# Local attention layers: scaling the rotated queries in two halves, the second behind the moments of the MLP's norm

**Trace summary.** How to read it: one execution, slowest core, us unless ns; L and a number is a source line. 1 busy time by engine, 2 the same in 40 slices (tenths; PEclk the granted TensorE clock), 3 DMA queues, 4 the chain that set the end, 5 groups by cost and what they waited for, 6 DMA issues and landing times. The chain is left out here.

```text
span 740.8 us, 18448 instructions; the slowest of 8 cores (728.0 to 740.8 us)
## 1 busy us (share of the span) xinstructions
PE 613.2 (83%) x7452; PEld 392.5 (53%) x7452; DVE 501.9 (68%) x1015; ACT 411.9 (56%) x796; POOL 330.7 (45%) x262
## 2 busy tenths in 40 slices
PE   5289898889999998974888887888888888898784
PEld 2044454435555575732556665656665566565564
DVE  4965444485665432545888887888988878888842
ACT  3313123178678842232667776776777777777641
POOL 1243212221211001037767775676777666775601
PEclk9679989999999999986999999999999999999956
DMA  8006000072202000042161153225115322111110
GB/s 265 28 2 209 1 0 1 0 213 56 57 12 47 1 2 0 1 138 76 41 197 44 48 151 115 59 53 188 45 48 151 109 60 59 48 46 48 44 38 11
DMA packets 18756, 50.23 MB, mean 68 GB/s; under 512 B 5680, under 2 KB 6704, under 8 KB 17520
## 3 DMA queue, kind: packets, MB, share of 16 engines
q1 hardware_dynamic: 17952, 34.62, 17.3%
q10 hardware_dynamic: 720, 14.44, 5.7%
HBM read 27.22 MB, written 0.20 MB: 37 GB/s over the span
## 5 line engine op out<-in xcount | busy, mean ns | idle before, releaser
L1716 PE MATMUL banks<-lay_weights,lay_xT 128*128 128x512 f32 x216 | 114.8, 618 | 2.2 <-ACT lay_xT L1816 2.2
L2047 POOL TENSOR_TENSOR lay_rnorm<-lay_norm,constants_sb 128x16 f32<-128x16 f32 x36 | 111.4, 3095 | 1.5
L2030 POOL TENSOR_TENSOR lay_turned<-lay_raw,lay_table 128x1024 f32<-128x1024 f32 x36 | 85.5, 2376 | 53.0 <-ACT lay_raw L1824 48.2
L1824 ACT ACTIVATE lay_raw<-banks 128x512 f32<-128x512 f32 x72 | 42.7, 596 | 52.4 <-PE banks L1716 48.3
L99 POOL TENSOR_SCALAR norm_veps<-norm_moments 128x2 f32<-128x2 f32 x20 | 4.5, 223 | 149.8 <-DVE norm_moments L528 125.7
L1722 PE MATMUL banks<-constants_sb,lay_qk 128*128 128x128 f32 x288 | 46.4, 286 | 16.5 <-DVE lay_qk L1916 16.5
L1158 DVE TENSOR_REDUCE att_max<-banks 128x1 f32<-128x384 f32 (+3 forms) x48 | 28.9, 603 | 40.5 <-PE banks L1033 39.6
L1916 DVE TENSOR_TENSOR lay_qk<-lay_qk,lay_rnorm 128x1024 f32<-128x1024 f32 x36 | 48.5, 1347 | 7.1 <-DVE lay_x_mlp L1938 3.6
L1032 PE MATMUL banks<-att_qk 64*128 64x128 f32 (+3 forms) x128 | 51.4, 481 | 0.8 <-ACT att_qk L1103 0.8
L1722 PEld LDWEIGHTS banks<-constants_sb,lay_qk 128*128 128x128 f32 x288 | 35.1, 150 | 31.0 <-issue 20.9
L1788 PE MATMUL banks<-lay_probT,lay_v_blocks 64*64 64x32 f32 x2304 | 42.6, 223 | 8.5 <-DVE lay_scores L1982 5.3
(11 more groups left out here) (330 smaller groups left out, 1399.1 us busy)
## 6 DMA issues: line engine op xcount, KB each, us to landing
lay_v_blocks<-lay_v SPq DMA_DIRECT2D x276, 64.0 KB, 2.0
lay_weights<-layers ACTq DMA_DIRECT2D x5, 2820.0 KB, 12.6
weights_later_sb<-weights_later SPq DMA_DIRECT2D x1, 3787.5 KB, 14.8
att_qk<-att_rotated SPq DMA_DIRECT2D x54, 64.0 KB, 2.0
lay_weights<-layers SPq DMA_DIRECT2D x1, 2820.0 KB, 14.5
weights_sb<-weights SPq DMA_DIRECT2D x1, 2636.5 KB, 15.3
early_sb<-early SPq DMA_DIRECT2D x1, 1592.0 KB, 19.5
weights_sb<-weights SPq DMA_DIRECT2D x1, 617.0 KB, 8.1
```

The costliest lines, as they stand in the source:

```text
L1716: mm = e.matmul(out[:], lb.xT[:, at(n) * P:(at(n) + 1) * P], W(n, "qkv")[:, 512 * c:512 * (c + 1)], start=True, stop=True)
L1824: e.activation(lb.raw[:, o:o + 512], src[:], ACT.Copy).then_inc(read_signal(slot), 1)
L2030: e.tensor_tensor(halves(lb.part[:, part_of[what]]), halves(lb.raw[:, part_of[what]])[:, :, ::-1], sin.unsqueeze(1).to_broadcast([P, H7, 2 ...
L2047: e.tensor_tensor(lb.rn[:, k, h], lb.norm2[:, k, h], half.to_broadcast([P, H7]), ALU.pow).then_inc(s[f"rnorm_ready_{what}"], 1)
```

**Old kernel.**

| what | value |
|---|---|
| time, median of 3 runs | 740.97 us (738.1 to 774.63) |
| the profiled execution: its time | 742.76 us |
| its span, slowest core (4) | 740.8 us (cores: 728.0 to 740.8) |
| TensorE matmul busy | 613.2 us (83%) |
| VectorE busy | 501.9 us (68%) |
| ScalarE busy | 411.9 us (56%) |
| GpSimd busy | 330.7 us (45%) |
| VectorE in the 60 us from 500 to 560 | 50.76 us busy |
| TensorE in the same 60 us | 51.30 us busy, granted clock 1.00 |

**Reference program.**

```python
def attn_layer(x, Wqkv, qs, ksc, Wo):
    b, n, _ = x.shape
    qkv = x @ Wqkv
    q, k, v = jnp.split(qkv, 3, -1)
    ...
    q = l2norm(q) * qs
    k = l2norm(k) * ksc
    freqs, scale = rotary_tables(n)
    cos, sin = (jnp.cos(freqs), jnp.sin(freqs))
    q = q * cos * scale + rotate_half(q) * sin * scale
    inv = 1.0 / scale
    k = k * cos * inv + rotate_half(k) * sin * inv
    out = local_attention(q, k, v)
    out = out.transpose(0, 2, 1, 3).reshape(b, n, INNER)
    return out @ Wo
def ffn_layer(x, g, bln, W1, b1, W2, b2):
    mu = x.mean(-1, keepdims=True)
    var = ((x - mu) ** 2).mean(-1, keepdims=True)
    xn = (x - mu) / jnp.sqrt(var + 1e-05) * g + bln
    hg = xn @ W1 + b1
    a, gate = jnp.split(hg, 2, -1)
    return a * jax.nn.gelu(gate, approximate=False) @ W2 + b2
for i in range(DEPTH):
    x = attn_layer(shift_tokens(x), Wqkv[i], q_scale[i], k_scale[i], Wo[i]) + x
    x = ffn_layer(shift_tokens(x), ln_g[i], ln_b[i], W1[i], b1[i], W2[i], b2[i]) + x
```

**Patch.**

`scale_q`, one product of 128 x 1024 elements, becomes `scale_q0` and `scale_q1`, each of eight heads (128 x 512). The first stands where the whole stood, the second behind the moments of tile n-1 and before its normalization. Each half of the query transposes waits for its own half. The keys' product stays whole.

```diff
     "vector": (
-        "M1:-1 squares_q:0 D1:-1 N1:-1 straight_q:0 add_q:0 value:-2 straight_k:0 mlp:-2 add_k:0 scale_k:0 out:-1 scale_q:0 "
-        "shift:-1 moments:-1 normalize:-1 M0:0 squares_k:1 D0:0 N0:0"
+        "M1:-1 squares_q:0 D1:-1 N1:-1 straight_q:0 add_q:0 value:-2 straight_k:0 mlp:-2 add_k:0 scale_k:0 out:-1 scale_q0:0 "
+        "shift:-1 moments:-1 scale_q1:0 normalize:-1 M0:0 squares_k:1 D0:0 N0:0"
     ),
...
                 elif what in ("qT", "kT"):
-                    if SLOT[what, i, n] < SLOT[what, 1 - i, n]:
-                        e.wait_ge(s[f"normed_{what[0]}"], n + 1)
+                    if what == "qT":
+                        e.wait_ge(s["normed_q"], NU * n + i + 1)
+                    elif SLOT[what, i, n] < SLOT[what, 1 - i, n]:
+                        e.wait_ge(s["normed_k"], n + 1)
...
-            def scale(what, n):
+            def scale(what, i, n):
                 e.wait_ge(s[f"rotated_{what}"], n + 1)
                 e.wait_ge(s[f"rnorm_ready_{what}"], n + 1)
-                qk = heads(lb.qk[:, part_of[what]])
-                e.tensor_tensor(qk, qk, lb.rn[:, n % NORM_BUFFERS, heads_of[what]].unsqueeze(2).to_broadcast([P, H7, DK7]),
-                                ALU.mult).then_inc(s[f"normed_{what}"], 1)
+                first, count = (0, H7) if what == "k" else (i * UNIT, UNIT)
+                qk = heads(lb.qk[:, part_of[what]])[:, first:first + count]
+                rn = lb.rn[:, n % NORM_BUFFERS, heads_of[what]][:, first:first + count]
+                e.tensor_tensor(qk, qk, rn.unsqueeze(2).to_broadcast([P, count, DK7]), ALU.mult).then_inc(s[f"normed_{what}"], 1)
```

More of the change, by code:

```diff
@@ L2003, in _ @@
             e.tensor_copy(lb.mask[:].rearrange("p a k -> p (a k)"), late["band_masks"]).then_inc(s["constants_ready"], 1)
-            own = {"straight": straight, "squares": squares, "add": add, "scale": scale}
+            own = {"straight": straight, "squares": squares, "add": add}
             for what, i, n in work_of("vector"):
@@ L2011, in _ @@
                     divide(NU * n + i)
+                elif what[:-2] == "scale":
+                    scale(what[-1], i, n)
                 elif what[:-2] in own:
```

**Forecast.** The prediction saw the last stage bound by a chain alternating between vector and tensor engine with little slack; 0.47 us in 17 tiles gave 8 us, 741 - 8 = 733 us, 8 times in 10 between 728 and 739.

**Effect.** Change in run time: +3.9%.

The kernel after takes 770.15 us (median of 10 runs) against 742.06 us for the kernel before (10 runs): the ratio is 1.0394, with a 95% interval of 1.0368 to 1.042. It is 28 us slower, where 8 us less had been forecast.

A forecast was written before the change was run, and what follows sets the result against it.

The forecast's parts named there:

- a gain of 0.47 us in each of 17 tiles: Last stage: earlier transposes, scores and maxima save 0.47 us a tile, 8 us in sum; the transposes' wait caps it near 11 us.
- The transposes of the first eight query heads: On the tensor engine: released after the product's first half, they move up about 0.55 us, with the keys' transposes as new limit.
- the scores to move up by 0.45 to 0.5 us: Scalar copy, scores and maxima follow the earlier transposes, less a little for the projection in between: 0.45 to 0.5 us.
- the transposes' wait: Tensor engine's wait for the queries' product in the last stage: 18 times, 11.3 us in total, capping the gain near 11 us.
- The extra instruction: Vector engine: two halves of 0.69 us against 1.22 us cost 0.16 us more, which falls into idle time.
- The normalization was to move by only about 0.25 us: The reciprocal root before it moves only about 0.25 us, since GpSimd works on the table until 558.07.
- "Nothing is added elsewhere": Last stage: the extra 0.16 us falls into idle time and no other cost arises.
- the normalization done ahead of the new maxima: Vector engine: with the root moved by about 0.25 us, the normalization still comes before the earlier maxima.
- The way to end slower that was named: Something else holds the maxima, and 18 extra instructions of 0.16 us on the busiest chain cost 3 us: 744 us.

**Why the prediction was wrong.**

The prediction took the change as a gain of 0.47 us in each of 17 tiles and forecast 733 us; the kernel took 770.15 us instead of 742.06 us.

**The main cause.** GpSimd's rotation product of the next tile's keys now starts just ahead of a half of the MLP's normalization, and VectorE's small operation, two inputs of which lie in SBUF, stands still until GpSimd's product of 2.35 us has ended: 2.45 us instead of 0.28 us, in 15 of 18 tiles. With nothing changed but a wait that keeps GpSimd's product behind the normalization, the normalization takes 0.28 us in every tile and a tile takes 20.4 us instead of 22.9 us (20.8 us before the change). And the kernel before, with an idle reduction that puts the normalization about 0.1 us behind GpSimd's start, took 1.0756 times as long with none of the change in it, while a reduction 0.4 us shorter, which left the second half 0.04 us ahead, cost nothing.

Two things brought the two together. GpSimd's product moved 0.53 us ahead with the projection that it waits for. The normalization moved only 0.19 us, since GpSimd's addition of epsilon, which leads to its root, took 0.57 us instead of 0.23 us beside the second half of the queries' product. The lead of the first half's end over GpSimd's start went from 0.27 us to less than nothing, -0.06 us. That the lead would have stayed without the second half in that place is an estimate from the rows; no run tested it.

The Trainium skill, "SBUF — State Buffer", section "Who interferes with whom", states that a VectorE instruction with two SBUF inputs contends with a GpSimd instruction that reads SBUF. Its section "SBUF: two separate sides" adds that whichever of the two starts first gets the shared pair of ports for its whole instruction and the other blocks. By that rule the trace agrees: 2.33 to 2.45 us on VectorE, ending about 0.1 us after GpSimd's product.

**Point by point.**

- The transposes of the first eight query heads were to go after the first half of the product, and the scores to move up by 0.45 to 0.5 us. Right: they moved up by 0.53 us, the transposes' wait fell from 11.3 us to 0.2 us in total, and with the blocking taken away a tile is 0.4 us shorter. The first half itself was taken as 0.69 us long and took 0.93 us.
- The extra instruction was to cost 0.16 us and to fall into idle time. Right: the two halves take 0.12 us more than the whole did, and VectorE still idles 0.79 us for the root behind them.
- The normalization was to move by only about 0.25 us, because GpSimd would work on its table as long as before. The number is near (0.19 us), but by luck, for the reason was wrong: the table took 1.18 us instead of 1.71 us and ended 0.53 us earlier. What held the root was the addition of epsilon, drawn out from 0.23 us to 0.57 us beside the second half of the queries' product, which the prediction did not have.
- "Nothing is added elsewhere", and the normalization done ahead of the new maxima: this step failed. The prediction moved the normalization by 0.25 us and never asked what else moves by the full 0.53 us, the keys' projection and GpSimd's product behind it, and what they would meet. It is the missing term, +2.17 us for the drawn-out half, of which 2.0 us reach the tile.
- TensorE's clock was left out of the sum, and it is the second term. In the gap of 2.25 us TensorE idles; behind 11 of 15 such gaps on one core the projections take up to 1.92 us instead of 1.02 us, and the granted clock over 60 us falls from 1.00 to 0.94. With filler products in the gap, the clock came back and a tile went from 22.9 to 22.4 us, so it is worth about 0.5 us.
- The way to end slower that was named (18 instructions of 0.16 us, 744 us) was not the one that occurred.

The terms together, from 20.8 us a tile: less 0.4 for the early scores, plus 2.0 for the blocking, plus 0.5 for the clock make 22.9 us. This sum closes of itself, since each term is the difference of two measured tiles; the length of the stage is the check that is independent of it. Over the stage, from the first to the last normalization, the median core went from 356.3 to 384.6 us, 28.3 us more. That is all of what the whole span of the median core gained in the same two executions (27.8 us) and of the 28.1 us between the measured times.

**What stays open.** How much the split brings in whole time once nothing is blocked: 756.31 against 766.97 us on one chip and 759.71 against 762.74 us on another, both too scattered for an interval. The traces say 0.4 us a tile, which is an estimate of about 7 us in 17 tiles. Whether the early scores alone make it is not shown, as the wait on GpSimd was not run in the kernel before. Open is also how much of the collision comes from the early release and how much from the drawn-out addition: with both halves put side by side the normalization was blocked too (812.01 us against 766.97 us), but the moments came later there as well.

**What to carry to other kernels.**

When a change makes an engine start earlier, list what else it releases, and lay the new start of each GpSimd instruction beside the VectorE instructions that read two SBUF operands: here the first half of the normalization ended 0.27 us ahead of GpSimd's product, and losing that lead cost 28 us. Ask of GpSimd's small instructions too what VectorE now does beside them. If two such instructions come that close, fix their order with a semaphore instead of leaving it to the timing. In a profile the sign is a small instruction whose mean has grown (0.28 to 2.2 us) and that ends with a long one on GpSimd.

**What else the runs showed of the hardware.**

Not every pair of instructions on GpSimd and VectorE stood in each other's way. One stretch of the kernel after, GpSimd and then VectorE:

```profile
555.51 2.37 POOL L2035 TENSOR_TENSOR lay_turned<-lay_raw,lay_table 128x1024 f32<-128x1024 f32 x1 [3.11 <-ACT lay_raw L1826]
557.83 2.94 POOL L2052 TENSOR_TENSOR lay_rnorm<-lay_norm,constants_sb 128x16 f32<-128x16 f32 x1
```

```profile
556.18 0.69 DVE L1985 TENSOR_TENSOR lay_scores<-banks,lay_max 128x512 f32<-128x512 f32 x1
556.79 1.21 DVE L1906 TENSOR_REDUCE lay_squares<-lay_sq 128x16 f32<-128x1024 f32 x1
...
558.86 0.69 DVE L1999 TENSOR_TENSOR lay_prob<-lay_prob,lay_rsum 128x512 f32<-128x512 f32 x1
```

During the same rotation product that blocks the normalization elsewhere, a product with one operand in PSUM and a reduction keep their 0.69 and 1.21 us. During the reciprocal root of 16 norms (2.94 us), a product with both inputs in SBUF keeps its 0.69 us. The Trainium skill, "SBUF — State Buffer", section "SBUF: two separate sides", says the pair is held for the whole instruction; for this power, with 16 elements a partition in 2.94 us, the measurement shows no such hold at 558.86, and the measurement decides. The other direction showed too: GpSimd's table took 1.71 us beside the whole product of the queries and 1.18 us beside its first half, and ended 0.58 us behind the product both times.
